# The second half of a state-space layer becomes steps inside the following attention

### Which function is being tuned?

```python
# context attention ("mixed"): 16 heads of 16, causal self attention plus cross attention to ctx
y = einsum('bhqk,bhkd->bhqd', softmax(where(causal, q k^T, -inf)), v)
y = y + einsum('bhqk,bhkd->bhqd', softmax(qc kc^T), vc)
x = layernorm(x + y.merge_heads() @ Wp + bp)
# experts: the tokens in 2 micro-batches x 8 experts x 128 tokens; token group e of each half goes to expert e
x_attn = layernorm(x) @ attn_w + attn_b + x
x = layernorm(x + gelu(expert_mlp(x_attn) @ next_w + next_b))
# state space: each batch alone, along its 512 positions
xc = depthwise_conv4(x); delta, B_in, C = split(xc @ in_proj.T + b); delta = softplus(delta)
A_bar = exp(delta * A); B_bar = scale(A_bar, A) * B_in
h[t] = A_bar[t] * h[t-1] + B_bar[t]
x = layernorm(x + (C * h) @ out_proj.T + b)
# block attention a1: 16 heads of 32, masked after the softmax, each batch alone
x = ln1(x); q, k, v = heads(ln(x)); o = (softmax(q k^T / sqrt(32)) * mask) v; x_out = x + o @ li1 + b
```

### Which lines change?

- Batches lie in slots 0, 2, 1, 3 of `X` (`BATCH_IN`), on loading, on storing and for the context. Expert e then takes tiles of slots 0 and 1 (e below 4) or 2 and 3, so the first four experts complete slots 0 and 1.
- The state space for slots 0 and 1 still runs beside experts 4 to 7. The one for slots 2 and 3 is no longer issued after the experts: the 32 steps of `state_chain` are handed to `attention_steps` of a1. Those that take a PSUM bank (turn, in, proj) compete there as `lazy`; the others follow when their needs are met, VectorE steps spaced by three times their modelled length.
- Its tiles lie in the room of a1's second value buffer, second y buffer and residual buffer, so the values of batch 1, the first residual of batch 0 and the results of batch 1 wait for it. The preparation of batch 2 in a1 moves four blocks later.
- In the mixed attention ScalarE, not VectorE, copies the turned maxima from PSUM; the last batch does cross attention before self attention; the weights of `MIXED` differ, and the model counts the clearing of the slots at the start.

```diff
--- before.py
+++ after.py
...
+BATCH_IN = 0, 2, 1, 3
...
-MIXED = Policy(900, 900, 350, 400, -160, 140, -50, 350, 50, -40, 200, 200, 2.6, 4.5)
+MIXED = Policy(900, 900, 350, 350, -10, 140, -30, 350, 70, -40, 200, 200, 2.6, 4.5)
...
-            sp.dma_start(self.batch(self.X, b), self.batch(xv, b)).then_inc(*self.lands("x_landed"))
+            sp.dma_start(self.batch(self.X, b), self.batch(xv, BATCH_IN[b])).then_inc(*self.lands("x_landed"))
...
+            able = [step for step in lazy if until(step) <= done]
+            if able and at >= STATE_FROM and side.idle and len(side.held) < 2:
+                yield start("full", max(side.next().back_at, *(ready[step] for step in until(able[0])))), policy.beside, lazy
...
+                if kind == "state":
+                    due = max([due, *(ready[step] for step in until((kind, n, *at)))])
                 for engine, ns in load(kind, n, *at):
                     due = pace.matmul("full", ns, due) if engine == "pe" else pace.run(engine, ns, due)
+                ready[kind, n, *at] = due
+                for step in [step for step in others if until(step) <= done]:
+                    others.remove(step)
+                    (engine, ns), *_ = load(*step)
+                    due = max([0.0, *(ready[need] for need in until(step))])
+                    if engine == "dve":
+                        due = max(due, ready["state", "dve"])
+                        ready["state", "dve"] = due + STATE_APART * ns
+                    later_on(due, engine, step)
...
-                later_on(end, "act" if summed else "dve", ("tops_turned", n))
+                later_on(end, "act", ("tops_turned", n))
...
-                bank.back_at = pace.run("act" if summed else "dve", 500, max(due, ready["tops", n - 1]))
+                bank.back_at = pace.run("act", 500, max(due, ready["tops", n - 1]))
...
+            if then == "rest" and tiled > 1:
+                pace.run("dve", 1200 * tiled * ((k_slots - 1) // 2), 0)
+                pace.run("pool", 980 * tiled * (k_slots // 2 + q_slots - 1), 0)
...
-        while weighs or values or totals or waiting:
+        while weighs or values or totals or waiting or lazy:
...
+            elif steps is lazy:
+                step = next(step for step in lazy if until(step) <= done)
+                lazy.remove(step)
+                yield from give(step)
...
                                 ).then_inc(*up("tops_made", n))
-            elif part == "tops_turned" and not summed:
-                if n:
-                    v.wait_ge(*has(f"peak{(n - 1) % q_slots}", n - 1))
-                v.wait_ge(*self.full("turn_tops", n))
...
-                mask="causal" if own else None, pairs=False, summed=False, nk=T if own else CTX, add=not own, y=ys[b % 2][:, h, :], vw=D + 1,
+                mask="causal" if own else None, pairs=False, summed=False, nk=T if own else CTX, add=own == (b == NB - 1), y=ys[b % 2][:, h, :], vw=D + 1,
...
-                y_after=lambda: [self.full("residual", "mx", b - 2, TB - 1)] if own and b >= 2 else [],
+                y_after=lambda: [self.full("residual", "mx", b - 2, TB - 1)] if own == (b < NB - 1) and b >= 2 else [],
                 needs={("own", b, KC - 1)} if own else {("own", b, KC - 1), ("context", b, 0)})
-        jobs = [job(b, kind, 2 * pair + i) for b in range(NB) for kind in ("self", "cross") for pair in range(NG // 2) for i in range(2)]
-        at_job = {(j.b, j.add, j.g): n for n, j in enumerate(jobs)}
+        jobs = [job(b, kind, 2 * pair + i) for b in range(NB) for kind in (("self", "cross") if b < NB - 1 else ("cross", "self")) for pair in range(NG // 2) for i in range(2)]
+        at_job = {(j.b, j.nk == CTX, j.g): n for n, j in enumerate(jobs)}
+        added = lambda b: at_job[b, b < NB - 1, NG - 1]
...
-                begin = block_of(b, True, 3)
+                begin = block_of(b, True, 3 if b + 1 < NB - 1 else 2)
...
+        def tiles_of(e):
+            at = 2 * TB * (e // TB) + e % TB
+            return self.X[:, at:at + TB + 1:TB, :]
...
-        state = self.state_space(scope, psum)
-        next(state)
+        self.load_state()
+        self.load_inputs("a1")
+        state = self.state_beside(scope, psum)
 
...
         for e, *part in in_step(E, parts, 5):
             step = 5 * e + next(s for s, some in enumerate(parts) if tuple(part) in some)
             if step > at:
-                if late <= at < late + 19:
-                    next(state)
+                if late <= at:
+                    next(state, None)
...
+        whole = lambda part, s=0, n=TB: [(part, s, i) for i in range(n)]
+        steps = [whole("turn", 0, KC), whole("turn", 1, KC), [("conv", 0, 0)], [("conv", 0, 1)], [("conv", 1, 0)], [("conv", 1, 1)],
+                 [("residual", 0), ("residual", 1)], whole("in", 0, 3), [], [("softplus",)], [("delta",), ("decay",)], [("scan",)], whole("proj", 0),
+                 [("stats", 0)], [("out", 0), ("park", 0), *whole("proj", 1)], [("stats", 1), ("first stats",)],
+                 [("out", 1), ("park", 1), ("first norm",)], [("first affine",)], [("first own",)]]
+        for step in steps:
+            for part in step:
+                if part[0].startswith("first"):
+                    first(*part)
+                    continue
+                if part == ("turn", 0, 0):
+                    self.nc.tensor.wait_ge(*has("normed", "ex_out", TB - 1))
+                for engine in engines:
+                    engine(*part)
+            yield
...
         yn = inputs.yn if cross else [sb(f"yn{i}", [P, KC, T]) for i in range(2)]
-        vals = [sb(f"v{i}", [P, nkb, HD]) for i in range(1 if cross else 2)]
+        roomy = sb("v", [P, 2 * KC * (T + 2) if not cross else nkb * HD])
+        vals = [*([] if cross else [sb("v0", [P, nkb, HD])]), roomy[:, 0:nkb * HD].rearrange("p (b d) -> p b d", b=nkb)]
...
         xh = xb if cross else sb("xh", [P, TB, C])
+        if not cross:
+            xp, xc = roomy[:, :].rearrange("p (s k t) -> p s k t", s=2, k=KC), ys[1][:, :, :].rearrange("p (s k) t -> p s k t", s=2)
+            bt, cc = (xb[:, TB // 2 * i:TB // 2 * i + TB // 2, :].rearrange("p i c -> p (i c)") for i in range(2))
+            u = StateSet(xp, xc, *(xp[:, i // 2, i % 2, 0:T] for i in range(4)), xc[:, 0, 0, :], bt, xc[:, 0, 1, :], cc)
+            state = self.state_space(1, u, lambda: self.spare)
+        state_chain = [] if cross else [("state", s, kind, i) for kind, ss, n in (
+            ("edges", 1, 1), ("turn", 2, KC), ("conv", 2, KC), ("residual", 2, 1), ("in", 1, 3), ("softplus", 1, 1), ("delta", 1, 1),
+            ("decay", 1, 1), ("scan", 1, 1), ("proj", 2, TB), ("stats", 2, 1), ("out", 2, 1), ("park", 2, 1)) for s in range(ss) for i in range(n)]
         groups = self.groups_of(nkb)
...
-                y_after=lambda: [self.full("residual", tag, b - len(ys), TB - 1)] if b >= len(ys) else [],
+                y_after=lambda: [self.full("residual", tag, b - len(ys), TB - 1)] if b >= len(ys) else
+                                [self.full("residual", "ss", 3, TB - 1)] if b and not cross else [],
...
-                    late = 0 if b else 4
-                    lay(b, 0, *first_of(b + 1, late - 5 if b else 0, late - 3), *own_of(b + 1, late + 1, late + 3, late + 4, late + 5),
+                    late = 0 if b > 1 else 4
+                    lay(b, 0, *first_of(b + 1, late - 5 if b > 1 else 0, late - 3), *own_of(b + 1, late + 1, late + 3, late + 4, late + 5),
...
+            if part == "state":
+                state[0](i, b, u)
...
-                return {("finish", b, TB - 1)} if b >= 0 else set()
+                return {("finish", b, TB - 1)} if b >= 0 else set(state_chain[-2:]) if not cross and b == -1 else set()
+            if part == "state":
+                kind, s, i = at[0], b, at[1]
+                every = lambda kind, ss, n: {("state", s, kind, i) for s in ss for i in range(n)}
+                return {"edges": set(), "turn": {("state", 0, "edges", 0)}, "conv": {("state", s, "turn", i)}, "residual": every("turn", [s], KC),
+                        "in": every("conv", range(2), KC), "softplus": every("in", [0], 1), "delta": every("softplus", [0], 1),
+                        "decay": every("delta", [0], 1), "scan": every("decay", [0], 1) | every("in", [0], 3),
+                        "proj": every("scan", [0], 1) | every("residual", [s], 1), "stats": every("proj", [s], TB),
+                        "out": every("stats", [s], 1), "park": every("out", [s], 1)}[kind]
...
+                if i == "first_stats" and b >= 2:
+                    return {("state", b - 2, "park", 0)}
...
+                    needs |= {("state", 0, "scan", 0)} if b == 1 else set()
...
+            if part == "state":
+                return {"turn": [("pe", 440), ("act", 1200)], "conv": [("dve", 2300)], "residual": [("pool", 2600)], "edges": [("pool", 900)],
```

(159 more changed lines are left out.)

93 lines of the change are left out of this document (35 added, 58 removed).

### Where does the old version spend its time?

One profiled execution on the slowest core, in us unless ns is written; L12 is line 12 of the kernel. 1 busy time (PEld: TensorE's weight loads), 2 busy tenths in 40 slices (PEclk: granted clock), 3 DMA queues, 4 the chain that ended last, 5 costly groups with the idle time before them and its releaser, 6 DMA issues. The chain is left out here.

```text
span 3735.2 us, 61586 instructions
## 1 busy us (share of the span) xinstructions
PE 3284.9 (88%) x22796; PEld 2124.6 (57%) x22796; DVE 2270.9 (61%) x4545; ACT 1664.5 (45%) x3072; POOL 1050.5 (28%) x1281
## 2 busy tenths in 40 slices
PE   6888999999988858989685999999999968899998
PEld 3554545545437745655473555555556537778787
DVE  6788787787943466655366766766766525433442
ACT  1136666566662313444431555455555644223222
POOL 1030120301210123443341555545455543000000
PEclk9989999999998978999896999999999989999999
DMA  2031222222214116554205435343344111222111
GB/s 73 1 74 45 68 52 67 54 47 70 55 25 155 67 42 84 84 81 71 72 32 68 70 48 74 49 62 60 59 61 64 32 41 57 74 64 85 59 60 57
DMA packets 144641, 229.59 MB, mean 61 GB/s; under 512 B 40916, under 2 KB 84696, under 8 KB 141400
## 3 DMA queue, kind: packets, MB, share of 16 engines
q1 hardware_dynamic: 129048, 216.21, 28.0%
q10 hardware_dynamic: 15296, 9.45, 1.0%
HBM read 99.39 MB, written 8.91 MB: 29 GB/s over the span
## 5 line engine op out<-in xcount | busy, mean ns | idle before, releaser
L1123 DVE TENSOR_REDUCE a_mp<-bank 128x1 f32<-128x384 f32 (+2 forms) x1280 | 684.2, 590 | 367.3 <-PE bank L972 366.6
L1079 ACT ACTIVATE a_p<-bank 128x512 f32<-128x512 f32 (+1 forms) x1088 | 586.6, 600 | 475.7 <-PE bank L1002 344.2
L1125 DVE TENSOR_REDUCE mx_mp<-bank 128x2 f32<-128x512 f32 (+2 forms) x1088 | 611.2, 621 | 104.2 <-PE bank L972 65.5
L1079 ACT ACTIVATE mx_p<-bank 128x512 f32<-128x512 f32 (+3 forms) x1088 | 524.1, 571 | 268.3 <-PE bank L1002 267.0
L1164 POOL TENSOR_TENSOR a_pair<-a_p 128x512 f32<-128x512 f32 x384 | 490.9, 1309 | 481.5 <-ACT a_p L1079 397.4
L1002 PE MATMUL bank<-a_qs,a_ks 128*128 128x512 f32 (+1 forms) x1088 | 461.1, 439 | 31.1 <-DVE a_mp L1123 12.7
L972 PE MATMUL bank<-a_ks,a_qs 126*128 126x384 f32 (+2 forms) x1280 | 450.4, 396 | 41.9 <-ACT a_v L2035 9.4
L276 POOL TENSOR_TENSOR rs<-ve,neghalf 128x4 f32<-128x4 f32 (+2 forms) x80 | 78.7, 984 | 1101.3 <-DVE ve L271 1057.7
L1002 PEld LDWEIGHTS bank<-a_qs,a_ks 128*128 128x128 f32 (+1 forms) x1088 | 199.4, 187 | 260.8 <-issue 164.4
L972 PEld LDWEIGHTS bank<-a_ks,a_qs 126*128 126x128 f32 x1280 | 247.4, 196 | 124.5 <-DVE a_mp L1123 30.0
L972 PEld LDWEIGHTS bank<-mx_ks,mx_qs 62*128 62x128 f32 x2176 | 180.3, 192 | 186.1 <-issue 133.7
(11 more groups left out here) (308 smaller groups left out, 5591.3 us busy)
## 6 DMA issues: line engine op xcount, KB each, us to landing
sf_raw<-in_h_w SPq DMA_DIRECT2D x64, 512.0 KB, 3.5
a_ks<-a_kh SPq DMA_DIRECT2D x96, 192.0 KB, 4.5
ex_w<-in_L_ffn_w SPq DMA_DIRECT2D x16, 1024.0 KB, 5.8
a_qs<-a_qh SPq DMA_DIRECT2D x64, 256.0 KB, 6.6
mx_ks<-mx_kh SPq DMA_DIRECT2D x192, 64.0 KB, 2.2
a_ks<-a_kl SPq DMA_DIRECT2D x48, 192.0 KB, 5.2
mx_qs<-mx_qh SPq DMA_DIRECT2D x128, 64.0 KB, 2.2
mx_rec<-mx_flat SPq DMA_DIRECT2D x128, 64.0 KB, 2.0
```

Source lines behind the costliest of these rows:

```text
L1079: act.activation(probs[place % len(probs)][0:kp, q0:T], self.bank(part, n, kb, h)[0:kp, q0:T], ACT.Exp, scale=scale).then_inc(*self.frees( ...
L1123: v.tensor_reduce(best[:, j:j + 1, i, s], bank[:, 0:w], AX.X, ALU.max).then_inc(*self.frees(part, n, *at, r))
L1125: v.tensor_reduce(best[:, r:HG:tiled, i, s], bank.rearrange("p (k c) -> p k c", k=HT)[:, :, 0:w], AX.X, ALU.max).then_inc(*self.frees(part ...
```

### What were the times without the change?

| | us |
|---|---|
| median of 3 runs (lowest to highest) | 3734.82 (3734.59 to 3739.67) |
| profiled execution, its own time | 3736.43 |
| profiled execution, span | 3735.2 |

### What did the forecast say?

The prediction took PE (TensorE) to bound early a1, and the gap before it to be a serial VectorE chain. It summed -44.6 + 11 + 6 - 4 = -31.6 us to 3703 us, between 3688 and 3722.

### Did it help?

Run time stayed within half a per cent, down by 0.24%.

| | before | after |
|---|---|---|
| median of 10 runs each (lowest to highest) | 3738.76 us (3730.93 to 3744.61) | 3727.62 us (3724.07 to 3735.74) |
| ratio after to before, 95% interval | | 0.9976 (0.9966 to 0.9987) |
| span of the profiled execution | 3735.2 us | 3726.8 us |

A forecast was written before the change was run, and what follows sets the result against it.

The forecast's parts named there:

- the forecast of 32 us: Whole kernel: the predicted net gain, -44.6 + 11 + 6 - 4 = -31.6 us, giving 3703 us; chance of faster 0.94.
- The gap goes, 44.6 us: Between the last expert's output and a1: the second state-space half running alone is moved away, saving 44.6 us.
- About 11 us come back as TensorE work in a1: Early a1: moved matmuls of 3.6 + 3.6 + 5.7 us and turns of some 3 us, counted as 11 us.
- About 6 us of new waits, and no other cost in a1: a1: VectorE work ahead of maxima and splits PE waits for, plus ScalarE table loads, counted as 6 us.
- VectorE has room, but its work stands ahead of maxima that TensorE waits for: Early a1: some 28 us of moved VectorE work fits 62 idle us per 150, but precedes maxima and splits.
- the table loads that were named for ScalarE: a1: ScalarE gets table loads from the moved work, counted within the 6 us of new waits.
- The stretch that was read: Early a1 before the change: PE busy 138.4 of 150 us at clock 0.99, VectorE 88, ScalarE 73.
- A stall at the seam of batches 0 and 1: a1: a late chain stalls PE by more than the 32 us gained, about 3745 us; chance of slower 0.03.
- The mixed attention gives 4 us: Mixed attention: 32 copies, 21 us, move from VectorE to ScalarE and the last batch is reordered; gain 4 us.

### Why the forecast of 32 us was wrong

In what follows a1 is the attention that follows the experts and the state space, the chain is the state-space half that was moved into it, batch 0 is the time from a1's first instruction to its fourth result, and batch 1 the time from there to the eighth.

The main cause: **moving the second state-space half into a1 brought nothing, since a1 became 42.4 us longer, just what the closed gap saved (42.5 us).** The edits of the mixed attention alone, on the kernel before, took 3723.66 us against 3738.71 (ratio 0.9957, 0.9941 to 0.9974), so they account for the whole measured gain (ratio 0.9976, 0.9966 to 0.9987). With the state space moved as well the kernel took 3727.62 us, 4 us more, and the traces of these two kernels say the same: the gap gave 42.2 us, a1 took 41.9 and the experts 4.6.

Point by point, as the prediction had it:

- *The gap goes, 44.6 us.* Right: from the last expert's output to the first work of a1 it fell from 44.6 to 2 us.
- *About 11 us come back as TensorE work in a1.* Too low by 4 us. The matmuls were added up to 16 us, and 5 were taken off as waiting and a low clock in the gap. With the chain's instructions left out but the order kept, TensorE was busy 14.9 us less in batch 0 (144.1 to 129.1) and batch 0 was 15.5 us shorter (181.0 to 165.5). With only the input product and the projection narrowed it was 8.7 us less busy and 8.2 us shorter. TensorE still had 36 to 37.5 us of idle time in batch 0 in each of these, so the added matmuls came on top of it and did not make it less. It isn't the same idle time, though. The waits for DMA (key stacks and maxima) fell from 20.8 to 8.6 us when the chain's instructions were there, so these did fill part of them; but they brought 8.0 us of waits for the chain's own VectorE steps, and the waits for maxima on VectorE grew by 7.5 us. The eight projections show it best: where two follow each other, the next waits some 0.6 us for VectorE to drain the bank of the one before, and the clock fell to 1.2 GHz meanwhile (granted clock 0.98, then 0.50; 1.19 us instead of 0.67 for the same two matmuls), so 13 us pass, where 5.7 were in the sum. The Trainium skill, in "Perfetto Trace Analysis", section "Optimizing Tensor Performance", has independent matmul groups rotate through different PSUM banks so that the evacuation of one overlaps the next; the trace agrees, as the cost of not doing so is these 0.6 us at each such step.
- *About 6 us of new waits, and no other cost in a1.* This is the step that failed. In a1 up to its last result, 42.4 us came back in three parts, each the difference of two traces, taken away one after the other: 13.3 us for the chain's instructions and the waits on them (465.3 to 452.0), **13.0 us for the order of a1's own instructions (452.0 to 439.0)**, and 16.1 us that stay with no chain at all (439.0 to 422.9 before). The 13.3 us are less than the 11 + 6 = 17 that were counted for them; the other 29.1 us had no term. The prediction weighed the chain's instructions alone. It did not ask what the program that orders a1 would do with them. Its model books the chain on TensorE and VectorE, so it picks other steps for a1 itself: it runs searches ahead and the weights of the second job come right behind their own maxima. With the chain's instructions absent and only this order kept, batch 0 took 165.5 us instead of 150.4 with the very same 813 matmuls. TensorE waited 13.4 us for maxima by DMA instead of 1.2. In the timed runs the order costs 13.2 us (3720.41 against 3707.19).
- *VectorE has room, but its work stands ahead of maxima that TensorE waits for.* Right in the main: with the chain's VectorE instructions one column wide the kernel took 3724.82 us, not told apart from 3727.62, and batch 0 was 7.3 us shorter in the trace, all of it idle time of TensorE (36.9 to 29.6). So VectorE's load is a minor part of the loss, though VectorE is busy 121 of 181 us there. Of the table loads that were named for ScalarE, three stand in batch 0, at 1.28 us each.
- *The stretch that was read.* The shares were read at 1450 to 1600 us of the kernel before, from 70 us after a1's start, where TensorE is busy 92% at a clock of 0.99. The chain went into the start of a1, where before the first result TensorE was busy 59.8 of 75.6 us at a clock of 0.82. The mean of the later stretch says nothing about that start.
- *A stall at the seam of batches 0 and 1, if the scan of the chain ends late, was named as the way to the other side.* Batch 1 did become longer, by 10.7 us, but not since it waited for the scan: with the chain left out it took 113.6 us, longer than with it. Putting the preparation of batch 2 back to its old place, with the chain still there, made batch 1 6.1 us shorter and a1 as a whole 3.9 us shorter in the trace, with no difference in the time that can be measured (3726.78 us). So the later preparation is probably part of the 16.1 us. What makes up the other 12 isn't settled; in batches 0 and 1 without the chain TensorE was busy 9.3 us longer than before (227.9 against 218.6, clock 0.94 in batch 1 instead of 1.00), and idle 7.2 us longer.
- *The mixed attention gives 4 us.* Wrong in size: its edits alone gave 15 us in the timed runs (16 by the ratio, with 10 to 22 in its interval), and the mixed attention ended 10.4 us earlier in that run's trace. One such trace isn't firm: in the seven traces with the new mixed attention it ended between 1120.9 and 1133.0 us, 1124.8 in the middle, against 1132.6 in the one trace before. Which of its edits (the copies on ScalarE, cross before self, the weights of the order) brings it was not run.
- The experts took 4.2 us longer, 206.9 against 202.7 us, for which the sum had no term; four other runs with the same state-space code beside them and the chain or its order in a1 had 206.0 to 207.0, the one without the chain 203.6. The cause is open.

### What carries over to other kernels?

Work moved from an exposed gap into a busy stage is free only if the stage's idle time shrinks by as much. Here the moved work filled 12 us of waits for DMA, but it brought as much idle time of its own kind (its drains, later maxima), so that its 14.9 us of matmuls came on top. So count the waits that the moved chain brings as well as those that it fills, and read the very stretch where it will be issued, with its clock, and not the mean of the stage. The Trainium skill, in "Perfetto Trace Analysis", section "Identifying Performance Opportunities", says that interleaving regimes with different contended engines may improve a kernel; here a VectorE chain was interleaved with a stage bound by TensorE, and the 42.4 us that came back show that the "may" is to be checked.

Where a program orders the instructions from a model of the engines, each step that is added also reorders the others. Keep the new order and leave the new instructions out: that run, beside the one that leaves out both, separates the cost of the work from the cost of the order (13.3 and 13.0 us here). And a change of several parts is timed part by part: the small one was the gain.

### What did the runs show of the hardware that was not expected?

The same 813 matmuls of batch 0 took 129.1 us of busy time in one order and 125.7 in another, at a granted clock of 0.85 and 0.90: here the waits cost TensorE twice, once as idle time (11.6 us) and once as a lower clock (3.5 us of busy time).
